# Self attention: the mix of the preceding tile ahead of the scores

### What does this kernel compute?

```python
qkv = x @ qkv_w + qkv_b                        # 16 heads of 64, 32 sequences of 32 rows
q, k, v = (qkv[0], qkv[1], qkv[2])
q, k = _rope(q, k, S, D)
attn = jnp.einsum('bhqd,bhkd->bhqk', q, k) / scale
attn = jax.nn.softmax(attn, axis=-1)
out = jnp.einsum('bhqk,bhkd->bhqd', attn, v)   # the mix
return out @ out_w + out_b
```

### Which lines change?

On TensorE the mix of the preceding tile (`head_mix`) is issued ahead of the scores (`head_scores`), and its wait on the rotary products is cut to the first two of the next tile's four pieces, those that free the two banks that it writes. On ScalarE the eviction of the mix (`mixed_hi`) is issued ahead of the eviction of the scores (`own_scores`), and on VectorE the low part of the mix (`mixed_lo`) ahead of the maxima of the scores (`below_max`). Exponentials and value evictions stay behind the score eviction. The last tile's step, written out by hand, keeps its order.

```diff
                 if first:
                     norm_std(2, TT)
                     load_table(ACT.Exp)
+                if not first:
+                    mixed_hi(t - 1)
                 own_scores(t)
                 if not first:
-                    mixed_hi(t - 1)
                     exps(t)
...
-                below_max(t)
                 if not first:
                     mixed_lo(t - 1)
+                below_max(t)
...
                 heads_t(t, first)
                 if nxt:
                     project_first(t + 1, isinstance(t, int) and t < 2)
-                head_scores(t)
                 if not first:
                     if nxt:
-                        pe.wait_ge(s["rope_ready"], t * 2 * QKC + 4 * QKC)
+                        pe.wait_ge(s["rope_ready"], t * 2 * QKC + 2 * QKC + 4)
                     head_mix(t - 1, 1 - par, isinstance(t, int) and t == 1)
+                head_scores(t)
                 if nxt:
                     for i in range(VC):
                         project_values(t + 1, i)
```

### What does the profiler show before the change?

The page is one execution under the profiler, slowest core; times in us unless marked ns, Lnnn a source line. Parts: engine busy times, 40 slices in busy tenths (PEclk is TensorE's granted clock), DMA queues, the critical chain, the costliest instruction groups (busy, mean ns, idle before and its releaser), DMA issues.

```text
span 673.0 us, 13218 instructions
## 1 busy us (share of the span) xinstructions
PE 639.9 (95%) x4270; PEld 551.6 (82%) x4270; DVE 488.7 (73%) x1033; ACT 337.4 (50%) x750; POOL 347.0 (52%) x376
## 2 busy tenths in 40 slices
PE   4899999999999999979999999799999999999997
PEld 4789999899999988767888878778888888888885
DVE  6557776677678887898777797757477777777773
ACT  3646666665665665144334355556444444444441
POOL 2442332232236572346755569017777777777950
PEclk9979999999999999999999999899999999999999
DMA  6611212111121100110000000001785565555501
GB/s 197 182 52 47 59 51 55 47 62 55 47 62 53 41 17 1 45 34 1 1 1 0 0 17 23 27 1 47 169 199 143 140 146 144 142 142 141 133 1 62
DMA packets 38542, 46.87 MB, mean 70 GB/s; under 512 B 6810, under 2 KB 29940, under 8 KB 38260
## 3 DMA queue, kind: packets, MB, share of 16 engines
q1 hardware_dynamic: 38516, 46.54, 26.2%
HBM read 45.18 MB, written 1.34 MB: 69 GB/s over the span
## 4 chain that ended last, share of the span: by engine, by line
PE 79%; DVE 11%; ACT 4%; DMA 2%; issue 2%; SPq 1%; DVEq 0%; ACTq 0%
PE ps L1246 19%; PE ps L1247 18%; PE ps L1248 18%; PE ps L1324 9%; PE ps L1314 5%; PE ps L1338 4%; PE ps L1283 2%; ACT sc L686 2%; PE ps L1476 1%; PE ps L1466 1%; DMA c_raw<-in_ctx 1%; DVE rsin L994 1%; DVE rcos L989 1%; DMA w_raw<-in_L_xattn_wq 1%; DVE pTd L1024 1%
## 5 line engine op out<-in xcount | busy, mean ns | idle before, releaser
L1176 DVE TENSOR_TENSOR h_lo<-hid,h_hi 128x512 fp32r<-128x512 f32 x80 | 73.1, 952 | 59.4 <-ACT h_hi L778 59.4
L491 POOL TENSOR_TENSOR w_hi<-w_raw,ones 128x256 fp32r<-128x256 f32 x80 | 75.9, 949 | 69.7 <-PE ps L1248 69.3
L398 POOL TENSOR_TENSOR qd<-q,halfmask 128x256 f32<-128x256 f32 x32 | 23.2, 725 | 149.6 <-PE ps L1314 131.0
L493 POOL TENSOR_TENSOR w_lo<-w_raw,w_hi 128x256 fp32r<-128x256 f32 x80 | 84.0, 1050 | 6.3
L778 ACT ACTIVATE h_hi<-hid 128x512 fp32r<-128x512 f32 x80 | 46.3, 624 | 80.9 <-PE ps L1248 78.6
L1192 DVE TENSOR_TENSOR hid<-hid,cwb 128x512 f32<-128x512 f32 x64 | 71.4, 1154 | 1.2 <-ACT hid L768 0.6
L594 ACT ACTIVATE probs<-ps,nmax 128x257 f32<-128x257 f32 x128 | 59.1, 475 | 26.2 <-DVE nmax L868 26.2
L768 ACT ACTIVATE hid<-ps,hbias 128x512 f32<-128x512 f32 x80 | 55.0, 689 | 31.4 <-PE ps L1248 27.4
L1324 PEld LDWEIGHTS ps<-v,probsT 128*128 128x128 f32 x512 | 61.2, 196 | 11.6 <-issue 10.4
L479 POOL TENSOR_TENSOR rot<-rcos,rbias 128x512 f32<-128x512 f32 x28 | 36.5, 1303 | 64.0 <-DVE rcos L989 64.0
L1246 PE MATMUL ps<-xT_hi,w_hi 128*128 128x512 f32 x160 | 63.3, 396 | 4.4 <-ACT sc L686 3.2
(11 more groups left out here) (222 smaller groups left out, 1698.5 us busy)
## 6 DMA issues: line engine op xcount, KB each, us to landing
cwb<-cw_scratch SPq DMA_DIRECT2D x64, 256.0 KB, 3.9
c_raw<-in_ctx SPq DMA_DIRECT2D x32, 256.0 KB, 2.6
w_raw<-in_L_ffn_w SPq DMA_DIRECT2D x64, 128.0 KB, 3.4
wraw<-in_L_attn_qkv_w SPq DMA_DIRECT2D x24, 128.0 KB, 2.1
w_raw<-in_L_ffn_sw SPq DMA_DIRECT2D x16, 128.0 KB, 2.4
resid<-in_x SPq DMA_DIRECT2D x2, 512.0 KB, 4.0
vb<-vl_scratch SPq DMA_DIRECT2D x4, 256.0 KB, 5.0
w_raw<-in_L_attn_qkv_b SPq DMA_DIRECT2D x1, 1024.0 KB, 7.8
```

Source lines behind the costliest of these rows:

```text
L491: nc.gpsimd.tensor_tensor(hi, raw, one, ALU.mult).then_inc(s["ffn_hi_ready"], 1)
L493: return nc.gpsimd.tensor_tensor(lo, raw, f32(hi), ALU.subtract)
L1176: nc.vector.tensor_tensor(h_lo[par][:, cols], hid[par][:, cols], f32(h_hi[par][:, cols]), ALU.subtract)\
```

### How long did it take before?

| what | value |
|---|---|
| median of 3 runs | 679.0 us (672.83 to 679.4) |
| the profiled execution | 674.77 us, span 673.0 us |
| PE (TensorE matmul) busy | 639.9 us, 95% of the span |
| DVE (VectorE) busy | 488.7 us, 73% |
| ACT (ScalarE) busy | 337.4 us, 50% |
| POOL (GpSimd) busy | 347.0 us, 52% |
| PE busy from 348 to 366 us | 17.58 of 18.00 us |
| granted TensorE clock from 348 to 366 us | 1.00 of full speed |

### What happened to the run time?

Slower: a run takes 2.0% more time than it did.

| what | before | after |
|---|---|---|
| median of 6 runs each | 677.73 us | 692.12 us (684.51 to 696.24) |
| ratio, 95% interval | | 1.0196 [1.0144, 1.0248] |
| profiled execution, span | 673.0 us | 682.8 us |
| mean granted TensorE clock of that execution | 0.992 | 0.989 |
| the six steps that have the new order | 111.07 us | 122.77 us |

The change is slower by 14.4 us in the medians. The ratio leaves out the changed kernel's slowest execution (696.24 us), which fell in a slower state, and so compares 691.01 with 677.73 us. The profiled execution of the changed kernel is the shortest of its six; the six steps are 11.70 us longer in it. They begin 2.48 us earlier (301.19 against 303.67 us); in the first 50 us the granted clock was 1.00 there and 0.93 before. What follows them is 0.6 us longer, so the profiled spans lie 9.8 us apart.

What follows compares the result with a forecast made beforehand. TensorE, busy for nearly all of each 18.0 us step, was taken as the bound, with the scores' chain gating the output projection; six steps at 1.9 us add 11 us, giving 690 us, range 682 to 694.

Steps and rivals of the forecast that it cites:

- The gate: Wait before the output projection: ended by ScalarE's eviction of the first half of the values, not the low part.
- the old wait: TensorE's wait before the output projection in the kernel before: some 0.6 us after the transposes.
- the strongest case against the forecast: Low part of the mix truly gates the output projection: 0.6 us removed in six steps, about 675 us; no separate chance.
- The size of the new wait: Before the output projection: TensorE waits about 2.5 us per step instead of 0.6, period 19.8 to 20 us.
- the second half of the ground: Within a step: nothing is shortened except small gaps, perhaps 0.2 us a step.
- The clock: Granted TensorE clock in the six steps: the prediction states no term for it.
- The sum: Six steps with the new order: 6 x 1.9 is 11 us later, predicted time 690 us.

### Why the forecast of a slower kernel was right, and which terms were off

**The main cause.** The kernel became slower because TensorE's next wait in the step depends on the scores, not on the mix. The output projection may only start when ScalarE has evicted the first half of the next tile's values, and that eviction stands behind the eviction of the scores, the maxima, the subtraction and the exponentials. With the mix moved ahead of the scores, the chain starts 1.90 us later in the step (8.79 us after its start in place of 6.89), and the mix is no longer there to cover it. The idle time ahead of the output projection grew from 0.42 to 2.08 us, and a step at full clock from 18.0 to 19.65 us. With the order on TensorE alone changed, the kernel took 689.96 us against 678.86 before; with the whole change, but that half of the values evicted ahead of the exponentials, it took 682.76 us. Part of the price stays even so, because TensorE meets the late chain a second time: with that half moved, it waits 1.04 us at the next step's transposes. The kernel before with the same move took 675.54 us, so between the two orders 7.2 us are left. With the order of the evictions alone changed, which held back the scores' eviction by about 3 us, the kernel took 698.05 us. The cause is thus the late start of the scores' chain; in the changed kernel it is paid at the wait ahead of the output projection.

**The gate: right.** The profile before named VectorE's low part of the mix as what ended this wait. The forecast went by the program instead: TensorE needs only the first half of the low part there, which is done earlier, so it must be the values' eviction. Moving that one eviction in the kernel before removed the wait, cut the step from 18.0 to 17.36 us, and gave 675.54 us against 678.86. The forecast's 0.6 us for the old wait, worked out from the work that fills the gap, fits the 0.64 us by which the step fell; the row itself has 0.42 us of idle time. Had the low part been the gate, the change would by the forecast's sum have gained some 4 us, which was the strongest case against the forecast.

**The size of the new wait: too large.** The forecast added 1.9 us to a step, on the ground that the mix of 1.97 us no longer covers the chain and that nothing gets shorter but small gaps, by perhaps 0.2 us. The steps at full clock grew by 1.65 us. The step that failed is the second half of the ground: the subtraction got shorter. It took 1.07 us before, where it began while a GpSimd operation was under way, and takes 0.69 us now, where it began ahead of one. Before:

```profile
351.43 1.29 POOL L479 TENSOR_TENSOR rot<-rcos,rbias 128x512 f32<-128x512 f32 x1
...
352.20 1.07 DVE L1007 TENSOR_TENSOR sc<-sc,smax 128x512 f32<-128x512 f32 x1
```

Behind the subtraction the chain lost 0.13 us of these 0.38 us again, nearly all of it between the starts of the exponentials and of the values' eviction (0.54 us before, 0.65 us now). So the time from the start of the scores to the output projection fell from 354.55 - 347.02 = 7.53 us to 356.75 - 349.47 = 7.28 us. The later start of 1.90 us less 0.25 us is the 1.65 us measured.

**The clock: left out.** The forecast assumed the full granted clock of the steps before. In the profiled execution of the changed kernel one step was granted 0.92 and took 21.17 us, 1.52 us more than its neighbours; a later one had 0.93. Both steps had 1.00 in the kernel before. In the first, TensorE came out of the new wait at the lower level. These are matmuls of the output projection right behind that wait (start us, us, engine, line, operation):

```profile
357.12 0.42 PE L1248 MATMUL ps<-wout_lo,oT_hi 128*128 128x256 f32 x1
357.34 0.41 PE L1249 MATMUL ps<-wout_hi,oT_lo 128*128 128x256 f32 x1
...
360.51 0.28 PE L1247 MATMUL ps<-wout_hi,oT_hi 128*128 128x256 f32 x1
360.63 0.28 PE L1248 MATMUL ps<-wout_lo,oT_hi 128*128 128x256 f32 x1
```

They start 0.21 us apart at first and 0.12 us apart from 360.3 on: the lower of the two levels, 1.2 GHz (256 columns in 0.21 us), and then 2.4 GHz. The page "TensorE: Matmul & The Clock Gate" of the Trainium skill, section "What's actually happening", says that the gate has these two levels and that activity lifts it; the two spacings agree.

The profiled executions of the other runs bear on whether the wait brings the lower clock. In the second to the fifth of the six steps, three kernels waited 2.0 to 2.5 us ahead of the output projection: the changed one, the one with TensorE's order alone changed and the one with the order of the evictions alone changed. In each of them two of these four steps were granted 0.92 or 0.93. The kernel before, with waits of 0.4 to 0.6 us there, and both kernels with the half of the values moved had 1.00 in all four. In the first and the sixth step the clock fell in kernels without this wait too (to 0.91 and 0.90 with the values moved). So the fall goes with the wait, but not with each one: two of the changed kernel's four steps had the same wait and kept the full clock, and what decides between them stays open.

**The sum.** Six steps at 1.9 us made 11 us, and 690 us from a median before of 679.0. The trace shows 11.70 us over the six steps, of which 1.52 us is the first of the steps at the lower clock. The medians lie 14.4 us apart, and part of that goes with the granted clock of the timed executions. Of 19 later executions of the kernel before, one at 0.995 had a span of 670.9 us and two at 0.977 had 680.7 and 683.0 us, which is some 0.54 us or more for each 0.001. The changed kernel's median execution was granted about 0.981, and the median one of those 19 (678.86 us) 0.986; by the 0.54 us this is 2.7 us (an estimate). At like clock the two kernels lie some 9 to 12 us apart: 688.8 us against 677.3 to 678.1 at 0.981, 692.2 against 680.7 and 683.0 at 0.977, and 682.8 at 0.989 against about 674 (between 675.6 at 0.987 and 672.8 at 0.991). The forecast of 690 us came close to 692.12 by luck in part: the two misses, a wait taken too long and a clock left out, go against each other.

### What carries over to other kernels?

Before work is moved ahead on a busy engine, ask what starts behind it: the operation pushed back may head the chain that releases the engine's next wait, and the work moved was its cover. Where a wait is on several semaphores, read from the program which one is needed first, as the row names only the last to finish; here one eviction, moved in front of the exponentials, was worth 0.4% to the kernel before (interval 0.0 to 0.8%) and cut the changed one's loss from 2.0% to 0.7%. A chain that starts late can be met at more than one place, so removing one wait does not give all of it back. Small repeated waits can have a second price where the granted clock falls after them, here 1.52 us in one step, so a sum made at full clock can come out too low.

### What did the runs show of the hardware?

When a VectorE operation that reads two operands from SBUF and a GpSimd operation that does so began almost together, one of them took its usual time and the other longer. In the changed kernel the subtraction began just ahead of GpSimd's bias addition and took 0.69 us, while the addition took 1.24 us:

```profile
354.67 1.24 POOL L487 TENSOR_TENSOR resid<-resid,bout 128x256 f32 x1
```

With TensorE's order alone changed, the addition came 0.01 us ahead of the subtraction; it took 0.73 us, and the subtraction 1.27 us:

```profile
381.66 0.73 POOL L487 TENSOR_TENSOR resid<-resid,bout 128x256 f32 x1
```

In both, one is longer by 0.5 to 0.6 us, and the other is not slowed. Starts 0.01 us apart do not tell which: in the changed kernel with the first half of the values evicted ahead of the exponentials, the subtraction took 1.28 us although it began 0.01 us ahead of the addition, at 358.41:

```profile
358.42 0.73 POOL L487 TENSOR_TENSOR resid<-resid,bout 128x256 f32 x1
```

The page "SBUF — State Buffer" of the Trainium skill, section "SBUF: two separate sides", says that the two engines share a port pair as an exclusive lock, held for a whole instruction by whichever begins first. These rows agree that one goes at its usual speed and the other waits; which begins first, they show only where the starts lie further apart, as in the changed kernel (354.64 and 354.67). The subtraction is on the chain to the output projection. Its 0.58 us, less 0.11 us by which the values' eviction follows the exponentials sooner (0.54 against 0.65 us), is 0.47 us. This is an estimate of why a step at full clock takes 20.10 us with TensorE's order alone changed and 19.65 us with the whole change.
